# Convolution products kept by diagonal, row sums by accumulating transposes, squares on ScalarE

## The chip, the cores and the metric

The kernel runs on one core of one Trainium2 chip. A time is the device time of one execution in microseconds (us); the kernel before was run three times. The engines are TensorE (PE for its matmuls, PEld for its weight loads), VectorE (DVE), ScalarE (ACT), GpSimd (POOL) and SyncE (SP, which only issues DMAs here). Each works through its own instructions in order, and semaphores tie them together.

## The reference

The reference is a network of two layers on x of shape (16, 128, 256): each layer is a gated attention-like part and a gated feed-forward part. The change touches only the first part of the first layer, a long convolution over products of context rows. With 16 heads of 8 rows each and a sequence of 256:

```
kv = einsum('bhil,bhjl->bijhl', k, v)              # k = v = ctx: 8 x 8 products a head
y = irfft(rfft(kv, 2L) * rfft(ssm_kernel, 2L))[..., :L]
out = y + kv * D
out = einsum('bijhl,bhil->bjhl', out, q)           # q = layernorm(x): sum over i
x = x + tanh(g_xattn[0]) * out
```

Because k and v are the same array, product (i, j) equals product (j, i), so 36 of the 64 are distinct. Behind it follow a layer norm, a mixture of experts with 16 experts and top 2, an attention with a window mask over ids, and a feed-forward part with ternary weights.

## The kernel before, in words

**Data.** The sequence (256) lies on 128 partitions in two halves (k = 0, 1). CT holds the context, CT[:, k, h, :] being head h with 8 rows of 16 batches, 128 values; QT holds the normalised x in the same form. For a head, kv is (2 halves x 36 pairs x 16 batches); the convolution is a matmul of it with a Toeplitz matrix T of the head, whose result y (2 x 576 values) stands in three PSUM banks. `prod` holds y times q: 8 slots of 128 values for each half, and the sum over the 8 slots is the output of the head, which must also be turned from (sequence, row) to (row, sequence).

**Work of one head h**, by engine:
- GpSimd, `products(h)` (L1050 to L1063): 8 operations that multiply rows of CT, the i-th giving pairs (i, 0..i), into kv. Head 0 is done by VectorE instead (L1177 to L1182).
- TensorE, `conv(h)` (L611 to L628): 6 fp32 matmuls, which wait for kv of the head and for VectorE to have read the banks of head h-2.
- VectorE (L1207, L1209): 15 operations that multiply y with q into prod. For each row i, L1207 multiplies pairs (i, 0..i) by row i of q into slot i, and L1209 multiplies the pairs (i, 0..i-1) by rows 0..i-1 of q into column i of slots 0..i-1.
- Row sums: slots 4 to 7 are added to slots 0 to 3. VectorE does half 0 (L1220, 512 values) and the first 256 values of half 1 (L1221), GpSimd the last 256 values of half 1 (L1073).
- TensorE, `token_sum(h)` (L629 to L647): for each half 4 matmuls with the slot as stationary operand and the identity moving (L645), summed in PSUM; that adds the 4 slots and turns them. Ahead of it stand two transposes (L642) of the already normalised tile h-4.
- VectorE, one head later: residual into X (L1216), then the statistics of the next layer norm (L1159, L1160).
- GpSimd, behind every second head: `rsqrt` (L1033 to L1047), four small operations that turn the statistics of two tiles into scale and shift; ScalarE then normalises a tile (L429) and copies the transposed tile h-4 out of PSUM (L458).

**Order.** Every engine's order is written out by hand. TensorE does conv(h), then token_sum(h-1). VectorE does the products of head h, the residual of h-1, the row sums of h, the statistics of h-1. GpSimd does products(h+2), its row sum of h, and in odd heads from 3 on rsqrt for tiles h-3 and h-2. ScalarE, for tile t, waits for rstd2, normalises t, and for t from 2 to 13 waits for res1 of t+2 and copies tile t-2. Ahead of head 2, ScalarE normalises x for the first time and copies the transposed result into QT (L440), on which VectorE's first products wait.

## Time and profile before

| what | us |
|---|---|
| three runs | 648.13, 650.19 (median), 650.87 |
| span of the profiled execution | 637.7 |
| busy in the span: TensorE, VectorE, GpSimd, ScalarE | 559.4, 487.7, 286.1, 306.0 |

The median of the runs is 12.5 us above the span of the profiled execution, whose own time apart from its span is not listed; the span runs from the first to the last instruction. A line of a profile names the engine, the line of the kernel, the operation, and the tiles out<-in by name (AR is the large work area that holds T, kv and prod; PS is PSUM). In a timeline the first number is the start, the second the time until the last instruction of the row ended, and xN how many instructions were merged; what stands in brackets is the idle time ahead and what ended it. An fp32 matmul appears as two records.

### The profile page before, as it was taken

The page shows a single profiled execution, that of the slowest core. Times are in us where ns is not written, and L with a number is a line of the kernel's source. Part 1 is how long each engine was busy: PE and PEld are TensorE (multiplying, and loading weights), DVE is VectorE, ACT ScalarE, POOL GpSimd, SP SyncE. Part 2 cuts the span into 40 slices and gives each one's busy share as a digit, 9 for nine tenths or more (in the row PEclk, how much of TensorE's full clock was granted, in tenths as well). Part 3 has the DMA queues.
Part 4 walks back from the last instruction along what each step waited for, and adds up shares of the span by engine and source line. Part 5 has one row for each costly group of instructions (what it writes and reads, how often), then busy time and mean ns, then how long its engine had stood idle before and what let it go on. Part 6 is the DMA issues. An engine that isn't in the chain of part 4 may idle for free.

```text
span 637.7 us, 11255 instructions
## 1 busy us (share of the span) xinstructions
PE 559.4 (88%) x3628; PEld 422.6 (66%) x3658; DVE 487.7 (76%) x1234; ACT 306.0 (48%) x918; POOL 286.1 (45%) x383
## 2 busy tenths in 40 slices
PE   1898989975999999768897899998998987899996
PEld 1676767734788875346665687777786876785554
DVE  4899999199475442799878998899878978556764
ACT  2601111430333336446777666666786565534542
POOL 4889994215555533367436743475323423000000
PEclk9999999987899999977999999999999999899999
DMA  7990010641767673110000100013100000000001
GB/s 248 332 304 21 17 34 18 147 134 45 213 190 215 198 135 109 31 34 25 10 1 28 33 9 1 19 34 104 47 2 2 1 1 1 1 1 9 34 33 58
DMA packets 40208, 45.87 MB, mean 72 GB/s; under 512 B 11470, under 2 KB 33304, under 8 KB 40152
## 3 DMA queue, kind: packets, MB, share of 16 engines
q1 hardware_dynamic: 29176, 28.11, 14.9%
q0 software_dynamic: 3792, 10.36, 6.9%
q10 hardware_dynamic: 7184, 6.69, 3.1%
q8 instruction: 31, 0.51, 0.3%
q14 instruction: 25, 0.20, 0.1%
HBM read 32.67 MB, written 12.48 MB: 71 GB/s over the span
## 4 chain that ended last, share of the span: by engine, by line
PE 44%; DVE 35%; ACT 9%; issue 7%; POOL 2%; DMA 2%; DVEq 0%; SPq 0%; ACTq 0%; POOLq 0%
PE PS L754 7%; PE PS L851 6%; ACT WE L555 6%; PE PS L921 5%; DVE WE L1395 4%; DVE AR L1207 4%; DVE R L1488 3%; PE PS L820 3%; PE PS L772 3%; DVE R L1487 3%; DVE AR L1209 3%; PE PS L935 3%; DVE AR L1220 2%; DVE WE L1399 2%; PE PS L741 2%
## 5 line engine op out<-in xcount | busy, mean ns | idle before, releaser
L555 ACT ACTIVATE WE<-PS,R 128x128 f32<-128x128 f32 x256 | 90.0, 377 | 27.7 <-DVE R L1488 27.4
L1135 POOL TENSOR_TENSOR WE<-WE 64x512 f32<-64x512 f32 x32 | 43.1, 1345 | 128.5 <-issue 98.5
L820 PE MATMUL PS<-AR,WE 128*128 128x128 f32 x512 | 69.2, 279 | 8.9 <-ACT WE L555 4.9
L820 PEld LDWEIGHTS PS<-AR,WE 128*128 128x128 f32 x512 | 69.1, 196 | 3.2 <-issue 1.0
L625 PE MATMUL PS<-AR 128*128 128x336 f32 (+1 forms) x192 | 51.2, 418 | 13.1 <-DMA AR<-Z 13.1
L1099 POOL DMA_INDIRECT XN<-Xn,tok x47 | 44.7, 951 | 39.7 <-PE PS L741 32.0
L547 ACT ACTIVATE WE<-PS 128x1024 f32<-128x1024 f32 x32 | 32.8, 1024 | 58.7 <-PE PS L831 56.0
L429 ACT ACTIVATE XN<-X,shift,rstd 128x256 f32<-128x256 f32 x32 | 17.6, 593 | 79.7 <-POOL shift L1047 79.7
L555 ACT ACTIVATION_READ_ACCUMULATOR WE<-PS,R 128x1 f32 x256 | 55.4, 216 | 0.0
L1060 POOL TENSOR_TENSOR AR<-CT 128x32 f32<-128x32 f32 (+3 forms) x120 | 53.9, 484 | 1.9 <-PE PS L625 1.8
L625 PEld LDWEIGHTS PS<-AR 128*128 128x128 f32 x192 | 36.4, 196 | 23.5 <-issue 14.2
L754 PE MATMUL PS<-WE,XN 128*128 x188 | 51.0, 394 | 1.1 <-issue 0.5
L1488 DVE TENSOR_SCALAR R<-R 128x4 f32<-128x4 f32 x64 | 43.5, 679 | 2.2
L1487 DVE TENSOR_REDUCE R<-PS 128x4 f32<-128x512 f32 x64 | 43.4, 678 | 0.8 <-PE PS L820 0.6
L842 PEld LDWEIGHTS PS<-WE,AR 128*64 128x64 f32 x512 | 27.8, 138 | 24.3 <-issue 17.4
L1137 POOL TENSOR_TENSOR WE<-WE 64x512 f32<-64x512 f32 x32 | 42.6, 1330 | 2.5
L1110 POOL DMA_INDIRECT AR<-YG,slotB x32 | 32.1, 1003 | 25.0 <-DMA YG<-XN 15.8
L1395 DVE TENSOR_TENSOR WE<-PS,cf 128x512 f32<-128x512 f32 x64 | 41.0, 683 | 2.4 <-PE PS L809 2.4
L1359 DVE TENSOR_TENSOR XN<-XN,PS 128x128 f32<-128x128 f32 x47 | 13.5, 288 | 36.9 <-ACT XN L484 32.4
L1504 DVE TENSOR_TENSOR WE<-WE,R 128x1024 f32<-128x1024 f32 x32 | 39.2, 1225 | 1.1
L921 PE MATMUL PS<-XN,AR 128*128 128x512 f16 x160 | 37.5, 380 | 1.0 <-DVE WE L1524 1.0
L831 PE MATMUL PS<-cf,WE 128*128 128x128 f32 x256 | 34.8, 280 | 3.7 <-DVE WE L1504 2.8
(201 smaller groups left out, 1289.8 us busy)
## 6 DMA issues: line engine op xcount, KB each, us to landing
YG<-XN ACTq DMA_DIRECT2D x47, 128.0 KB, 3.3
X<-in_x SPq DMA_DIRECT2D x4, 512.0 KB, 5.9
AR<-Z SPq DMA_DIRECT2D x4, 512.0 KB, 9.9
WE<-in_Wd SPq DMA_DIRECT2D x1, 2048.0 KB, 13.4
Xn<-XN SPq DMA_DIRECT2D x16, 128.0 KB, 1.8
AR<-in_Wo SPq DMA_DIRECT2D x1, 2048.0 KB, 11.9
Xm<-X SPq DMA_DIRECT2D x32, 64.0 KB
X<-Xm SPq DMA_DIRECT2D x8, 256.0 KB, 3.8
```

The source lines that it names most:

```text
L555: ins = nc.scalar.activation(P[:, u % 2, i, :], bank(a)[:, b * 128:(b + 1) * 128], ACT.Exp, bias=nm[:, u % 2, i:i + 1], scale=SCALE, accum ...
L625: ins = mm(dst, T[:, h, (lo - k) * 128:(lo - k + 1) * 128], kv[:, h % 2, k, n0:n0 + n], start=(k == 0), stop=(k == lo))
L754: ins = mm(bank(2 + m % 2)[:, 0:2 * I], xgT[:, m % 2, k, :], WGU[:, k, bass.ds(e, 1), :].rearrange("p e c -> p (e c)"), start=(k == 0), st ...
L820: ins = mm(bank(a)[:, b * 128:(b + 1) * 128], Q[:, u % 2, a, b * 128:(b + 1) * 128], keys[:, 4 * g + b, :], start=False, stop=(b == 3))
L921: ins = mm(bank(2 + 2 * (n % 2) + z)[0:m, :], w[:, k, c * 128:c * 128 + m], xp[g % 2][q][:, k, :], start=(k == 0 and q == 0), stop=(k == D ...
L1060: ins = tt(kv[:, h % 2, :, pair(i) * B:(pair(i) + n) * B].rearrange("p k (j b) -> p k j b", b=B), c[:, :, 0:n * B].rearrange("p k (j b) -> ...
L1099: pool.indirect_dma_start(out=xg[:, n % 4, :], out_offset=None, in_=Xn, in_offset=bass.IndirectOffsetOnAxis(ap=tok[:, n:n + 1], axis=0)).t ...
L1135: tt(Q[64:128, u % 2, 0, :], ra[64:128, u % 2, :], rbm[64:128, u % 2, :], ALU.add).then_inc(s.q_r, 1)
L1137: tt(Q[0:64, u % 2, 1, :], ra[0:64, u % 2, :], rbm[0:64, u % 2, :], ALU.add).then_inc(s.q_r, 1)
L1395: ins = tt(dst[:, u % 2, :].rearrange("p (b s) -> p b s", b=4), bank(3).rearrange("p (b s) -> p b s", b=4), w.unsqueeze(1).to_broadcast([1 ...
L1487: link(red(mx[:, u % 2, h], bank(a).rearrange("p (i k) -> p i k", i=4), AX, ALU.max))
L1488: ts(nm[:, u % 2, h], mx[:, u % 2, h], -SCALE, None, ALU.mult).then_inc(s.max_ready, 1)
```

## The change

- Pairs are kept by diagonal: diagonal d holds the pairs (j, j+d) for j = 0..7-d, one after the other. Diagonal 0 are the squares. A product of a whole diagonal is then one operation on plain contiguous rows.
- GpSimd's `products(h)` (and VectorE's for head 0) have 7 operations, d = 1..7. The squares are a new `squares(h)` on ScalarE, with a semaphore kv_sq on which conv(h) waits.
- VectorE multiplies y with q in 8 operations: diagonal 0 by all of q into slot 0, and for each d both uses of the diagonal in one operation, by rows 0..7-d of q into slot d and by rows d..7 into slot 8-d. `both` builds the two-block patterns. Slots now hold another mix of terms, but their sum is the same.
- GpSimd's row sum is gone. token_sum adds slots 6 and 7 of half 1 as well (6 instructions instead of 4 there, slots 4 and 5 being added by VectorE as before), and all its instructions are transposes that accumulate.

```diff
@@ -42,8 +42,8 @@
     ACT = mybir.ActivationFunctionType
     AX = mybir.AxisListType.X
 
-    def pair(i):
-        return i * (i + 1) // 2
+    def diag(d):
+        return (d * HD0 - d * (d - 1) // 2) * B
 
     ctx = ExitStack()
     with ctx:
@@ -429,6 +429,15 @@
                 nc.scalar.activation(XN[:, t, :], X[:, t, :], ACT.Identity, bias=shift[:, t:t + 1],
                                      scale=rstd[:, t:t + 1]).then_inc(signal, 1)
 
+            def squares(h):
+
+                act.wait_ge(ctx_in[h // 4], 16)
+                if h >= 2:
+                    act.wait_ge(s.y_ready, h - 1)
+                nc.scalar.activation(kv[:, h % 2, :, 0:HD0 * B], CT[:, :, h, :], ACT.Square).then_inc(s.kv_sq, 1)
+
+            squares(0)
+            squares(1)
             for c in range(5):
                 if c < 4:
                     act.wait_ge(s.rstd1, 4 * c + 4)
@@ -439,6 +448,8 @@
                         act.wait_ge(s.x_xp, u + 1)
                         nc.scalar.activation(QT[:, :, 2 * u:2 * u + 2, :].rearrange("p k t n -> p t k n"),
                                              bank(6 + u % 2).rearrange("p (t k n) -> p t k n", t=2, k=DK), ACT.Copy).then_inc(s.x_T, 1)
+                        if u == 1 or u == 4:
+                            squares((2, 3)[u // 4])
             act.wait_ge(s.small, 16)
             nc.scalar.activation(tg[:, :], gt[:, :], ACT.Tanh).then_inc(s.tg_ready, 1)
 
@@ -451,6 +462,8 @@
                 nc.scalar.activation(shu[:, g % 2, :], bank(2 * (g % 2) + 1), ACT.Copy).then_inc(s.sh_copied, 1)
 
             for t in range(NT):
+                if t + 4 < NT:
+                    squares(t + 4)
                 act.wait_ge(s.rstd2, t + 1)
                 normalise(t, s.xn2)
                 if 2 <= t < NT - 2:
@@ -613,6 +626,7 @@
                     pe.wait_ge(s.kv_first, 1)
                 else:
                     pe.wait_ge(s.kv_ready, h)
+                pe.wait_ge(s.kv_sq, h + 1)
                 if h % 4 == 0:
                     pe.wait_ge(toep[h // 4], 16)
                 if h >= 2:
@@ -629,7 +643,6 @@
             def token_sum(t):
 
                 pe.wait_ge(s.prod_ready, t + 1)
-                pe.wait_ge(s.prod_pool, t + 1)
                 if t == 0:
                     pe.wait_ge(s.x_T, NT // 2)
                 if t >= 2:
@@ -640,10 +653,10 @@
                     pe.wait_ge(s.xn2, t - 3)
                     for k in range(DK):
                         tr(bank(6 + t % 2)[:, 256 + k * 128:256 + (k + 1) * 128], XN[:, t - 4, k * 128:(k + 1) * 128], ident)
-                for k in range(DK):
-                    for i in range(4):
+                for k, slots in enumerate(((0, 1, 2, 3), (0, 1, 2, 3, 6, 7))):
+                    for i in slots:
                         ins = mm(bank(6 + t % 2)[:, k * 128:(k + 1) * 128], prod[:, t % 2, k, i * 128:(i + 1) * 128], ident,
-                                 start=(i == 0), stop=(i == 3))
+                                 start=(i == 0), stop=(i == slots[-1]), is_transpose=True)
                 ins.then_inc(s.out_ready, 1)
 
             def shared_up(g):
@@ -1054,12 +1067,9 @@
                     pool.wait_ge(s.kv_first, 1)
                 if h >= 2:
                     pool.wait_ge(s.y_ready, h - 1)
-                for i in range(HD0):
-                    n = i + 1
-                    c = CT[:, :, h, :]
-                    ins = tt(kv[:, h % 2, :, pair(i) * B:(pair(i) + n) * B].rearrange("p k (j b) -> p k j b", b=B),
-                             c[:, :, 0:n * B].rearrange("p k (j b) -> p k j b", b=B),
-                             c[:, :, i * B:(i + 1) * B].unsqueeze(2).to_broadcast([128, DK, n, B]), ALU.mult)
+                for d in range(1, HD0):
+                    n = (HD0 - d) * B
+                    ins = tt(kv[:, h % 2, :, diag(d):diag(d) + n], CT[:, :, h, 0:n], CT[:, :, h, d * B:], ALU.mult)
                 ins.then_inc(s.kv_ready, 1)
 
             rsqrt(0, 4, s.ln1_stats, 1, s.rstd1, True)
@@ -1069,9 +1079,6 @@
             for h in range(NT):
                 if h + 2 < NT:
                     products(h + 2)
-                pool.wait_ge(s.prod_raw, h + 1)
-                tt(prod[:, h % 2, 1, POOL_SUM:512], prod[:, h % 2, 1, POOL_SUM:512], prod[:, h % 2, 1, 512 + POOL_SUM:1024],
-                   ALU.add).then_inc(s.prod_pool, 1)
                 if h % 2 and h >= 3:
                     rsqrt(h - 3, 2, s.ln2_stats, h - 1, s.rstd2, True)
             rsqrt(NT - 2, 2, s.ln2_stats, NT, s.rstd2, True)
@@ -1165,6 +1172,11 @@
                 return ts(dst, X[:, t, :], mv[:, t, 0:1], rstd[:, t:t + 1], ALU.subtract, ALU.mult)
 
 
+            def both(first, step, n):
+
+                (part, parts), (half, halves) = first.ap[0], first.ap[1]
+                return bass.AP(first.tensor, first.offset, [[part, parts], [half, halves], [step, 2], [1, n]])
+
             nc.vector.memset(zk[:, :], 0.0).then_inc(s.zk_set, 1)
             dve.wait_ge(s.ssm, 32)
             tt(zk[:, 127:128], zk[:, 127:128], dsb[:, :], ALU.add).then_inc(s.zk_d, 1)
@@ -1174,11 +1186,9 @@
                     stats(t, None, s.ln1_stats if t == 4 * c + 3 else None)
                 if c == 0:
                     dve.wait_ge(ctx_in[0], 16)
-                    for i in range(HD0):
-                        n = i + 1
-                        ins = tt(kv[:, 0, :, pair(i) * B:(pair(i) + n) * B].rearrange("p k (j b) -> p k j b", b=B),
-                                 CT[:, :, 0, 0:n * B].rearrange("p k (j b) -> p k j b", b=B),
-                                 CT[:, :, 0, i * B:(i + 1) * B].unsqueeze(2).to_broadcast([128, DK, n, B]), ALU.mult)
+                    for d in range(1, HD0):
+                        n = (HD0 - d) * B
+                        ins = tt(kv[:, 0, :, diag(d):diag(d) + n], CT[:, :, 0, 0:n], CT[:, :, 0, d * B:], ALU.mult)
                     ins.then_inc(s.kv_first, 1)
             dve.wait_ge(s.ident_in, 16)
             dve.wait_ge(s.const, 16)
@@ -1194,19 +1204,18 @@
                         dve.wait_ge(s.x_T, h // 2 + 1)
                     if h >= 2:
                         dve.wait_ge(s.out_ready, h - 1)
-                    pr = prod[:, h % 2, :, :].rearrange("p k (i j b) -> p k i j b", i=HD0, j=HD0)
-                    q = QT[:, :, h, :].rearrange("p k (i b) -> p k i b", b=B)
+                    pr, q = prod[:, h % 2, :, :], QT[:, :, h, :]
                     p = 3 * (h % 2)
-                    for i in range(HD0):
-                        if i <= 5:
-                            y = bank(p, 2)[:, :, pair(i) * B:(pair(i) + i + 1) * B]
+                    tt(pr[:, :, 0:HD0 * B], bank(p, 2)[:, :, 0:HD0 * B], q, ALU.mult)
+                    for d in range(1, HD0):
+                        n = (HD0 - d) * B
+                        if d <= 2:
+                            y = bank(p, 2)[:, :, diag(d):diag(d) + n]
                         else:
-                            o = (pair(i) - PA) * B
-                            y = bank(p + 2)[:, 0:2 * PB * B].rearrange("p (k n) -> p k n", k=2)[:, :, o:o + (i + 1) * B]
-                        y = y.rearrange("p k (j b) -> p k j b", b=B)
-                        ins = tt(pr[:, :, i, 0:i + 1, :], y, q[:, :, i, :].unsqueeze(2).to_broadcast([128, DK, i + 1, B]), ALU.mult)
-                        if i:
-                            ins = tt(pr[:, :, 0:i, i, :], y[:, :, 0:i, :], q[:, :, 0:i, :], ALU.mult)
+                            o = diag(d) - PA * B
+                            y = bank(p + 2)[:, 0:2 * PB * B].rearrange("p (k n) -> p k n", k=2)[:, :, o:o + n]
+                        ins = tt(both(pr[:, :, d * 144:d * 144 + n], 1024 - 272 * d, n),
+                                 y.unsqueeze(2).to_broadcast([128, DK, 2, n]), both(q[:, :, 0:n], d * B, n), ALU.mult)
                     ins.then_inc(s.prod_raw, 1)
                 t = h - 1
                 if 0 <= t < NT:
@@ -1218,7 +1227,7 @@
                     dve.wait_ge(s.prod_raw, h + 1)
 
                     tt(prod[:, h % 2, 0, 0:512], prod[:, h % 2, 0, 0:512], prod[:, h % 2, 0, 512:1024], ALU.add)
-                    tt(prod[:, h % 2, 1, 0:POOL_SUM], prod[:, h % 2, 1, 0:POOL_SUM], prod[:, h % 2, 1, 512:512 + POOL_SUM],
+                    tt(prod[:, h % 2, 1, 0:DVE_SUM], prod[:, h % 2, 1, 0:DVE_SUM], prod[:, h % 2, 1, 512:512 + DVE_SUM],
                        ALU.add).then_inc(s.prod_ready, 1)
                 if 0 <= t < NT:
                     dve.wait_ge(s.res1, t + 1)
```

ScalarE in the middle of the stage; AR<-CT are the squares, XN<-X,shift,rstd is the normalisation, QT<-PS the copy. Before:

```order
L429 ACTIVATE XN<-X,shift,rstd 128x256 [waits rstd2]
L458 ACTIVATE QT<-PS 128x2x128 [waits res1]
L429 ACTIVATE XN<-X,shift,rstd 128x256 [waits rstd2]
L458 ACTIVATE QT<-PS 128x2x128 [waits res1]
L429 ACTIVATE XN<-X,shift,rstd 128x256 [waits rstd2]
```

and now:

```order
L437 ACTIVATE AR<-CT 128x2x128 [waits y_ready,ctx1]
L429 ACTIVATE XN<-X,shift,rstd 128x256 [waits rstd2]
L471 ACTIVATE QT<-PS 128x2x128 [waits res1]
L437 ACTIVATE AR<-CT 128x2x128 [waits y_ready,ctx2]
L429 ACTIVATE XN<-X,shift,rstd 128x256 [waits rstd2]
```

The squares of head t+4 stand ahead of the normalisation of tile t, behind the copy of the tile before.

VectorE, one head from its first product to the statistics, now (AR<-PS,QT are the products, AR<-AR the row sums); before, the first eight rows were the fifteen of L1207 and L1209:

```order
L1209 TENSOR_TENSOR AR<-PS,QT 128x2x128
L1217 TENSOR_TENSOR AR<-PS,QT 128x2x2x112
L1217 TENSOR_TENSOR AR<-PS,QT 128x2x2x96
L1217 TENSOR_TENSOR AR<-PS,QT 128x2x2x80
L1217 TENSOR_TENSOR AR<-PS,QT 128x2x2x64
L1217 TENSOR_TENSOR AR<-PS,QT 128x2x2x48
L1217 TENSOR_TENSOR AR<-PS,QT 128x2x2x32
L1217 TENSOR_TENSOR AR<-PS,QT 128x2x2x16
L1225 SCALAR_TENSOR_TENSOR X<-PS,tg,X 128x256
L1229 TENSOR_TENSOR AR<-AR 128x512
L1230 TENSOR_TENSOR AR<-AR 128x256
```

The residual and the sums stand where they stood.

TensorE, one head in the middle of the stage (PS<-cf,AR is the token sum, PS<-AR the convolution of the next head). Before:

```order
L642 MATMUL PS<-cf,XN 128x128 x2
L645 MATMUL PS<-cf,AR 128x128 x8
L625 MATMUL PS<-AR 128x336
L625 MATMUL PS<-AR 128x240
L625 MATMUL PS<-AR 128x336 x2
L625 MATMUL PS<-AR 128x240 x2
```

and now:

```order
L655 MATMUL PS<-cf,XN 128x128 x2
L658 MATMUL PS<-cf,AR 128x128 x10
L639 MATMUL PS<-AR 128x336
L639 MATMUL PS<-AR 128x240
L639 MATMUL PS<-AR 128x336 x2
L639 MATMUL PS<-AR 128x240 x2
```

Only the count of the token sum's instructions and their mode differ.

## Rows read from the trace of the kernel before

**Rows 1.** The page: span of the profiled execution.
```profile
span 637.7 us, 11255 instructions
```

**Rows 2.** 50 to 70 us: length; busy PE, PEld, DVE, ACT, POOL; clock; DMA share, GB/s.
```profile
50.00:70.00 20.00, 18.62 (x112) 15.19 (x111) 19.90 (x75) 3.10 (x7) 18.48 (x40) 1.00 0.08 27
```

**Rows 3.** Waits between 20 and 108 us: total us, times, longest.
```profile
PE PS L642 <- DVE AR L1221: 6.6, 11, 1.2
```

**Rows 4.** Timeline: start, duration; first product of heads 2 and 15.
```profile
32.69 0.32 DVE L1207 TENSOR_TENSOR AR<-PS,QT 128x32 f32<-128x32 f32 x2 [0.28 <-PE PS L625]
...
106.52 0.30 DVE L1207 TENSOR_TENSOR AR<-PS,QT 128x32 f32<-128x32 f32 x2
```

**Rows 5.** Timeline of VectorE over two heads.
```profile
64.61 1.05 DVE L1220 TENSOR_TENSOR AR<-AR 128x512 f32<-128x512 f32 x1
65.59 0.41 DVE L1221 TENSOR_TENSOR AR<-AR 128x256 f32<-128x256 f32 x1
65.92 0.41 DVE L1159 BATCH_NORM_STATS2 st<-X 128x6 f32<-128x256 f32 x1
66.48 0.32 DVE L1207 TENSOR_TENSOR AR<-PS,QT 128x32 f32<-128x32 f32 x2
...
68.96 0.42 DVE L1207 TENSOR_TENSOR AR<-PS,QT 128x256 f32<-128x256 f32 x1
69.29 0.38 DVE L1209 TENSOR_TENSOR AR<-PS,QT 128x224 f32<-128x224 f32 x1
69.59 0.48 DVE L1216 SCALAR_TENSOR_TENSOR X<-PS,tg,X 128x256 f32<-128x256 f32 x1
69.98 1.27 DVE L1220 TENSOR_TENSOR AR<-AR 128x512 f32<-128x512 f32 x1
...
72.03 0.41 DVE L1159 BATCH_NORM_STATS2 st<-X 128x6 f32<-128x256 f32 x1
```

**Rows 6.** Timeline, start of the stage, all engines.
```profile
23.82 1.04 PE L606 MATMUL PS<-cf,XN 128*128 128x128 f32 x8
...
25.35 0.69 DVE L1220 TENSOR_TENSOR AR<-AR 128x512 f32<-128x512 f32 x1
25.40 1.23 POOL L1073 TENSOR_TENSOR AR<-AR 128x256 f32<-128x256 f32 x1 [0.40 <-DVE AR L1209]
...
25.96 0.95 DVE L1221 TENSOR_TENSOR AR<-AR 128x256 f32<-128x256 f32 x1
...
29.57 3.08 PE L625 MATMUL PS<-AR 128*128 128x336 f32 x12
...
32.80 3.50 POOL L1060 TENSOR_TENSOR AR<-CT 128x32 f32<-128x32 f32 x8 [1.83 <-PE PS L625]
```

**Rows 7.** Timeline of GpSimd, TensorE and ScalarE beside rows 5.
```profile
65.20 0.54 POOL L1035 TENSOR_SCALAR rstd<-mv 128x2 f32<-128x2 f32 x1
66.33 1.95 PE L645 MATMUL PS<-cf,AR 128*128 128x128 f32 x16
67.27 0.60 ACT L429 ACTIVATE XN<-X,shift,rstd 128x256 f32<-128x256 f32 x1 [8.25 <-POOL shift L1047]
67.78 0.36 ACT L458 ACTIVATE QT<-PS 128x256 f32<-128x256 f32 x1
68.04 0.59 ACT L429 ACTIVATE XN<-X,shift,rstd 128x256 f32<-128x256 f32 x1
68.12 3.08 PE L625 MATMUL PS<-AR 128*128 128x336 f32 x12
```

**Rows 8.** Groups by line and form, 20 to 108 us: total us, mean ns.
```profile
L1060 POOL TENSOR_TENSOR AR<-CT 128x256 f32<-128x256 f32 x14 | 10.0, 712 | 0.0
```

**Rows 9.** Two stretches, columns as rows 2; the clock is third from the end.
```profile
24.00:26.00 2.00, 1.04 (x10) 0.83 (x9) 1.97 (x7) 2.00 (x5) 1.60 (x3) 1.00 1.14 296
126.00:128.00 2.00, 2.00 (x5) 0.94 (x5) 1.27 (x4) 0.43 (x2) 0.00 (x0) 0.55 0.97 161
```

**Rows 10.** Timeline of TensorE ahead of 126 us.
```profile
122.39 3.74 PE L673 MATMUL PS<-Wr,QT 128*128 128x16 f32 x32 [0.74 <-ACT QT L464]
```

More of the change, by code:

```diff
@@ L24 @@
 FFN_SCALE = 24
-POOL_SUM = 256
+DVE_SUM = 256
 PARTNER = [(i + 16) % 32 for i in range(32)]
@@ L280, in flamingo_kernel @@
         s.kv_first = sem("kv_first")
+        s.kv_sq = sem("kv_sq")
         s.kv_ready = sem("kv_ready")
@@ L284, in flamingo_kernel @@
         s.prod_ready = sem("prod_ready")
-        s.prod_pool = sem("prod_pool")
         s.sh_dn = sem("sh_dn")
```

## Prediction

> **What bounds the kernel now.** I read the page first: the span is 637.7 us [rows 1], and the three timed runs stand at 648.13 to 650.87, median 650.19, so about 12.5 us lie around the profiled span. The change works on one stage only, the 16 heads of the convolution, so the rest of the reading is of that stage, from about 20 to 114 us. The view of stretches shows VectorE busy 19.90 of 20 us there, TensorE 18.62 and GpSimd 18.48 [rows 2]: three engines are near full, and the view of waits has to say which one paces. It says that TensorE waits for VectorE's row sums (L1221), 11 times between 20 and 108 us [rows 3]; VectorE has no such wait of any size. So VectorE paces the stage. Head 2's products start at 32.69 and head 15's at 106.52 [rows 4]: 73.83 us for 13 heads, 5.68 us a head.
>
> The timeline of one head on VectorE [rows 5] tells what the 5.68 are made of. Fifteen products L1207/L1209 from 66.48 to 69.59: 3.11 us. The residual L1216 from 69.59 to 69.98: 0.39. The two row sums: from 64.61 to 65.92 = 1.31 in one head and from 69.98 to 72.03 = 2.05 in the next. The statistics from 65.92 to 66.48: 0.56. That makes 5.37 and 6.11, in turn. The sums alternate because GpSimd interferes: where GpSimd does a two-input operation on SBUF at the same time, L1220 takes 1.05 or 1.27; the first one, at 25.35, for which GpSimd was just free (its L1073 starts at 25.40, behind it), gave way to L1221 after 0.61 [rows 6]. L1221 takes 0.33 (65.59 to 65.92) when undisturbed. Clean sums are 0.61 + 0.33 = 0.94, so GpSimd costs VectorE 0.37 and 1.11 in turn, 0.74 a head.
>
> **The change part by part.**
> *Products on VectorE.* Fifteen instructions become eight, over the same 2048 elements (256 + 448 + 384 + ... + 64). The 256-element L1207 holds VectorE from 68.96 to 69.29, 0.33 us [rows 5]. With 15a + 2048b = 3.11 and a + 256b = 0.33: b = 1.03 ns an element, a = 0.067 us an instruction. Seven fewer save 0.47: 2.64 a head. The trace has no write that alternates between two distant blocks per half, as the new form does. Lower bound 2.6 (free); upper bound 3.1 (all gained is lost in the longer patterns). L1209 already writes with a jump after each 16 elements and costs no more than L1207, so I take 2.67.
> *Row sums.* VectorE's two stay. GpSimd's L1073 goes (1.23 where VectorE's L1220 and L1221 are in its way [rows 6]), and its quarter is added up on TensorE instead.
> *Token sum on TensorE.* Before: 8 matmuls, which the trace shows as 16 passes, from 66.33 to the next convolution at 68.12 [rows 7], 0.112 each, 1.79 in all. After: 10 instructions as transposes. The fp32 transposes L606 of the start take 1.04 for 8 with the tail of the last one [rows 6]; that tail is 1.95 - 1.79 = 0.16 for L645, so (1.04 - 0.16) / 8 = 0.11 each. So 1.1 instead of 1.79, 0.7 saved. The trace has no accumulating transpose: bounds 0.11 and 0.224 each (two passes); I take the L606 price. TensorE then needs 2.9 (convolution) + 1.1 + about 0.25 (the two transposes of L642) = 4.3 a head, and is not the bound at 4.9.
> *Products on GpSimd.* Eight become seven, the one of 256 elements goes: 0.71 [rows 8] less the overlap of starts, from 3.5 [rows 6] to about 2.85 a head. With the sum gone too, GpSimd is at 2.85 plus half of a 1.75 us rsqrt group (below), 3.7 to 3.9 a head: not the bound by itself.
> *Squares on ScalarE.* 16 more operations of 128x256. Nearest rows: 0.36 (L458, from PSUM) and 0.60 (L429, with bias and scale) [rows 7]; I take 0.42 and keep both ends. ScalarE is idle most of the time, so their length costs nothing, but their place does. The convolution of head h now waits for squares(h), and in ScalarE's order squares(h) stands behind the normalisation of tile h-5 and the copy of h-7. The normalisation waits for GpSimd's rsqrt group, which GpSimd does every second head behind products. That closes a loop over two heads: convolution of an odd head h-2 to GpSimd's next products, 3.23 (29.57 to 32.80 [rows 6]); products 2.85; rsqrt group from 65.20 to the normalisation at 67.27 = 2.07, of which 0.3 is a delay by VectorE's sum, so 1.77; normalisation 67.27 to 67.78 = 0.51; copy to 68.04 = 0.26; squares 0.42 and a signal of 0.05 [rows 7]. Sum 9.09. VectorE's sums must fall into it: products take GpSimd 2.85 and VectorE 2.67 + 0.39 until its sums, so the sums (0.94) land on the rsqrt group. With them the loop is 9.1 to 10.0, likelier the upper part: 9.8.
> *VectorE's own demand* is 2.67 + 0.39 + 0.94 + 0.56 = 4.56 a head, 9.1 for two, plus what GpSimd's last small product makes it wait (0 to 0.3).
> So two heads take max(9.1 to 9.7, 9.1 to 10.0): I take 9.8, 4.9 a head against 5.68.
>
> The skill's rule on this: the Trainium skill, "SBUF — State Buffer", section "Who interferes with whom", says that a VectorE instruction with two SBUF inputs and a GpSimd instruction that reads SBUF exclude each other for the whole instruction. By that rule the trace's 1.05 and 1.27 are a 0.6 behind somebody else's operation, and the changed products, with one input in PSUM, are never held up; a fair split of bandwidth instead would leave about half of the 0.74 in place (0.37 a head, 5 us over the stage).
>
> *The sum.* 13 heads by (5.68 - 4.9) = 10.1. Before head 2: token sum 0 is 0.7 shorter, two squares on ScalarE's start-up path take back up to 0.6: 0.1 to 0.4, say 0.3. Behind head 15's products start: products 0.44, sums 0.37 (the even pattern), token sum 0.7, 1.5 in all. Saved: 11.9. What follows the stage (logits, routing, experts) waits for its last token sum and not for a DMA or another engine, so it moves up whole. Profiled span 637.7 - 11.9 = 625.8; time 650.19 - 11.9 = 638.3.
>
> **The rivals.**
> 1. *The ScalarE loop does not close* (squares come early enough). Then VectorE alone paces at 4.6 to 4.7: 13 x 1.03 + 1.8 = 15.2, 635.0. For it: the loop without collisions is 9.09, equal to VectorE's 9.1. Against: the collisions are nearly forced by the phases.
> 2. *Accumulated transposes are not cheaper than matmuls.* 10 x 0.224 = 2.24, TensorE 2.9 + 2.24 + 0.25 = 5.4 and it becomes the bound: 13 x 0.28 = 3.6 minus nothing at the ends, 646.6. For it: no such instruction in the trace. Against: L606 shows 8 records for the 8 transposes of two tiles, L645 16 for 8 matmuls.
> 3. *The diagonal form is slow on VectorE*: 3.1 or a little more instead of 2.67, 5.0 to 5.1 a head plus waits, 5.2: 13 x 0.48 + 1.1 = 7.3, 642.9.
> 4. *Slower: the clock of TensorE drops in this stage.* Place: the convolutions and token sums. TensorE is less busy than before (4.3 of 4.9 with 1.35 of it transposes, against 5.0 of 5.68). At 1.2 GHz a head costs 8.6: 13 x (8.6 - 5.68) = 38, 688. It decides once the granted clock averages under 4.3 / 5.68 = 0.76. For it: in 126 to 128 us the granted clock is 0.55, behind 32 matmuls with only 16 columns (L673) [rows 9, 10]. Against: from 24 to 26 us TensorE does little but 128-column transposes, and is busy 1.04 of 2 us, at clock 1.00 [rows 9], and after the change no stretch without a convolution is longer than 2.2 us. The Trainium skill, "TensorE: Matmul & The Clock Gate", Part 4 (PE-mode transpose), holds that transposes do not count as busy for the clock; that speaks for this rival, and if it decides the time is the 688 above. The rows bear it out only where little columns follow transposes.
>
> **How the numbers follow.** Forecast 0.62; rival 1 0.14; rival 2 0.07; rival 3 0.10; rival 4 0.05; other 0.02. Predicted 638.3. The forecast's own range is 635.5 to 641 (two heads 9.4 to 10.1, ends and run spread of a microsecond); rival 1 and its low end (4.6 and clean ends) reach 633, rival 3 643 to 644.5. Range 633 to 644.5. About 0.5% (3.25 us) is what a measurement here can tell from no change: faster, under 646.9, holds forecast, rivals 1 and 3 and a third of rival 2, 0.88; the same 0.07; slower 0.05.
>
> **What would show it.** Head 2 to head 15 on VectorE in 64 us instead of 73.8; eight products in 2.6 to 2.7; L1229 near 0.69 more often than 1.05; ten transposes in 1.1; TensorE waiting for ScalarE's squares in every second head by 0.5 to 1 us and VectorE for TensorE behind it. Wrong if VectorE runs without gaps (rival 1), if transposes show two records or 0.2 us each (2), products over 3 us (3), or a granted clock under 0.9 between 30 and 100 us (4).

## The result: 1.9% faster in the repeated pairs, 2.8% in the first

| measurement | before, median | changed, median | ratio, 95% interval |
|---|---|---|---|
| first, 4 runs each | 650.53 | 631.92 | 0.9724 (0.9650 to 0.9798) |
| repeat a, 23 and 6 runs | 646.06 | 634.41 | 0.9809 (0.9776 to 0.9842) |
| repeat b, 11 and 6 runs | 647.89 | 633.48 | 0.9812 (0.9758 to 0.9865) |

The ratio compares only the fast runs of each kernel (not those more than 1.5% above its fastest), so it is not quite the quotient of the medians. The first measurement says 18.6 us less and lies below the predicted range (631.92 against 633 to 644.5); the ratios of the two repeats say about 12 us less, where 11.9 had been worked out. Both have to be explained.

The page of the changed kernel's profile:

```profile
span 631.3 us, 10981 instructions
PE 558.4 (88%) x3562; PEld 417.0 (66%) x3562; DVE 470.8 (75%) x1121; ACT 311.0 (49%) x934; POOL 264.7 (42%) x352
```

VectorE has lost 16.9 us of work, GpSimd 21.4, ScalarE has gained 5.0. The profiled execution took 633.53 us, 2.2 more than its span.

The last residual of the stage on VectorE, before and then changed (start, duration):

```profile
113.81 0.48 DVE L1216 SCALAR_TENSOR_TENSOR X<-PS,tg,X 128x256 f32<-128x256 f32 x1 [1.87 <-PE PS L645]
```

```profile
100.49 0.48 DVE L1225 SCALAR_TENSOR_TENSOR X<-PS,tg,X 128x256 f32<-128x256 f32 x1 [1.44 <-PE PS L658]
```

In this pair of profiles the stage ends 13.3 us earlier, but the span is only 6.4 shorter. The rest went behind the stage, where the clock of TensorE was lower (below).

Two heads in the middle of the changed stage, from the timeline, all engines:

```profile
61.86 3.15 PE L639 MATMUL PS<-AR 128*128 128x336 f32 x12 [0.96 <-issue]
62.45 0.47 DVE L1225 SCALAR_TENSOR_TENSOR X<-PS,tg,X 128x256 f32<-128x256 f32 x1
...
65.04 0.42 DVE L1209 TENSOR_TENSOR AR<-PS,QT 128x256 f32<-128x256 f32 x1 [0.50 <-PE PS L639]
65.06 1.26 PE L658 MATMUL PS<-cf,AR 128*128 128x128 f32 x10
65.15 2.95 POOL L1072 TENSOR_TENSOR AR<-CT 128x224 f32<-128x224 f32 x7 [1.05 <-PE PS L639]
...
66.15 3.08 PE L639 MATMUL PS<-AR 128*128 128x336 f32 x12
67.70 0.47 DVE L1225 SCALAR_TENSOR_TENSOR X<-PS,tg,X 128x256 f32<-128x256 f32 x1
68.09 0.69 DVE L1229 TENSOR_TENSOR AR<-AR 128x512 f32<-128x512 f32 x1
68.18 0.67 POOL L1048 TENSOR_SCALAR rstd<-mv 128x2 f32<-128x2 f32 x1
...
69.02 0.43 DVE L1166 BATCH_NORM_STATS2 st<-X 128x6 f32<-128x256 f32 x1
...
69.59 0.42 DVE L1209 TENSOR_TENSOR AR<-PS,QT 128x256 f32<-128x256 f32 x1
...
70.38 0.60 ACT L429 ACTIVATE XN<-X,shift,rstd 128x256 f32<-128x256 f32 x1 [6.73 <-POOL shift L1060]
...
71.15 0.41 ACT L437 ACTIVATE AR<-CT 128x256 f32<-128x256 f32 x1
...
71.65 3.15 PE L639 MATMUL PS<-AR 128*128 128x336 f32 x12 [0.96 <-issue]
```

Products on VectorE: 65.04 to 67.70, 2.66 us (before 3.11 [rows 5]). Sums: 68.09 to 69.02, 0.93 (before 1.31 and 2.05). Ten transposes: 65.06 to the next convolution at 66.15, 1.09 (before 1.79 [rows 7]). The convolution at 61.86 to the one at 71.65: 9.79 us for two heads. Both of these stood idle 0.96 us, which the profile books as "issue": what the second waits for is ScalarE's square at 71.15, done at 71.56.

### The profile page after: what moved, and what is told of

Its sections match the earlier page's. It is cut to its first block, busy times and chain, and to the rows that moved or that the text cites. A ratio compares the mean times of both kernels' runs of the same rounds, so it can differ in the third digit from the quotient of the medians.

```text
span 631.3 us, 10981 instructions
## 1 busy us (share of the span) xinstructions
PE 558.4 (88%) x3562; PEld 417.0 (66%) x3562; DVE 470.8 (75%) x1121; ACT 311.0 (49%) x934; POOL 264.7 (42%) x352
## 3 DMA queue, kind: packets, MB, share of 16 engines
q0 software_dynamic: 3792, 10.36, 7.0%
## 4 chain that ended last, share of the span: by engine, by line
PE 55%; DVE 24%; ACT 10%; issue 7%; POOL 1%; DMA 1%; DVEq 0%; SPq 0%; ACTq 0%; POOLq 0%
PE PS L767 7%; ACT WE L568 6%; PE PS L864 5%; PE PS L934 5%; PE PS L639 5%; PE PS L833 4%; DVE WE L1404 4%; PE PS L785 3%; DVE R L1497 3%; PE PS L948 3%; DVE R L1496 2%; PE PS L658 2%; PE PS L844 2%; PE PS L855 2%; PE PS L754 2%
## 5 line engine op out<-in xcount | busy, mean ns | idle before, releaser
L833 PEld LDWEIGHTS PS<-AR,WE 128*128 128x128 f32 x512 | 72.6, 205 | 3.8 <-issue 1.0
L833 PE MATMUL PS<-AR,WE 128*128 128x128 f32 x512 | 72.2, 287 | 0.0
L1072 POOL TENSOR_TENSOR AR<-CT 128x224 f32<-128x224 f32 (+6 forms) x105 | 46.8, 482 | 12.1 <-PE PS L639 12.1
L855 PEld LDWEIGHTS PS<-WE,AR 128*64 128x64 f32 x512 | 27.3, 136 | 23.8 <-issue 16.9
L1497 DVE TENSOR_SCALAR R<-R 128x4 f32<-128x4 f32 x64 | 40.9, 639 | 2.2
L1217 DVE TENSOR_TENSOR AR<-PS,QT 128x448 f32<-128x448 f32 (+6 forms) x112 | 38.4, 414 | 0.0
```

What stands on the lines that cost most here:

```text
L833: ins = mm(bank(a)[:, b * 128:(b + 1) * 128], Q[:, u % 2, a, b * 128:(b + 1) * 128], keys[:, 4 * g + b, :], start=False, stop=(b == 3))
L1072: ins = tt(kv[:, h % 2, :, diag(d):diag(d) + n], CT[:, :, h, 0:n], CT[:, :, h, d * B:], ALU.mult)
L1497: ts(nm[:, u % 2, h], mx[:, u % 2, h], -SCALE, None, ALU.mult).then_inc(s.max_ready, 1)
```

## The experiments

Twelve runs, in three groups of four, each group on one chip; the kernel before ran beside each. "us a head" is read in each kernel's profile from the second to the fifteenth residual of VectorE, 13 heads. A ratio is to the kernel before, run beside it on the same chip.

| kernel | us a head | ratio, 95% interval |
|---|---|---|
| before (first profile, and ctl) | 5.68, 5.67 | ctl 0.9999 (0.9971 to 1.0027) |
| the change (three profiles) | 4.79 | 0.9809, 0.9812 |
| plain | 5.31 | 0.9993 (0.9957 to 1.0028) |
| sum_only (two) | 5.01, 5.02 | 0.9795 (0.9754 to 0.9837), 0.9849 (0.9788 to 0.9909) |
| diag_only | 5.53 | 0.9996 (0.9959 to 1.0032) |
| poolsum | 5.20 | 0.9890 (0.9845 to 0.9935) |
| sq_pool | 4.78 | 0.9777 (0.9727 to 0.9828) |
| sq_early (two) | 4.53 | 0.9720 (0.9677 to 0.9763), 0.9746 (0.9695 to 0.9798) |
| sq_start | 4.53 | 0.9751 (0.9696 to 0.9805) |

**ctl, aft, aft_b: the same pair again.** No edit; the question is the 6 us between the stage and the first measurement.

ctl, expected: 

> The kernel before, unchanged, under another name: what its time is beside its own span and granted clock. The profile before had a span of 637.7 us at a mean granted clock of 0.971, the timed runs a median of 650.5. Theory 1 (the profiled execution of before was one at a high clock; its ordinary ones are about 10 us longer through the clock alone): spans of 645 to 650 at a mean clock of 0.95 to 0.96, what lies around the span is 2.2 us as in the changed kernel's profiled run, and the convolution stage is again 5.68 us a head. Theory 2 (12.5 us lie around the span of before and something of it went with the change): a span near 638 with a time near 650. Ratio to before 1.00 in both.

aft, expected: 

> The changed kernel once more, on the same chip as the others of this call. Theory 1 (the stage gives 12 to 13.5 us, all else is the clock granted behind it, which differs from execution to execution): two heads 9.8 us as in its first profile, ratio 0.975 to 0.985, spans that fall on one line with the mean granted clock. Theory 2 (the change has a lasting second effect of 5 us behind the stage): ratio 0.970 to 0.975 again, and at equal granted clock a span 18 us below before.

aft_b, expected: 

> The changed kernel again, with the kernel before beside it on this chip: how far the ratio moves between measurements of the same pair. So far 0.9724 (0.965 to 0.9798; four runs of each) and 0.9809 (0.9776 to 0.9842). If the stage's 12 us are the whole effect: 0.980 to 0.983. If the first measurement was the true one: 0.970 to 0.975.

Measured: what lies around a span is 1.8 us in every run of the kernel before, 2.2 in every run of the changed one, not 12.5. So the profiled execution of before, 637.7 + 1.8 = 639.5 us, was faster than all 63 later runs of that kernel (640.61 to 655.43, mean 646.7). Theory 1 holds in the main: the pace of the stage repeats to 0.01 us a head, and the ratio is 0.981 both times; theory 2 falls. Most of the spread goes with the clock. Over the 63 runs the time goes with the mean granted clock of the run (0.944 to 0.971) at 4.5 us for 0.01, correlation -0.87; over the changed kernel's 12 it is 4.9 us for 0.01, correlation -0.88. At equal clock of 0.962 the two lines give 646.8 and 633.8, 13.0 us apart. The clock is not all of it: the first profile of before and ctl's both have a mean clock of 0.971, with spans of 637.7 and 640.4 us, and by the line an execution at 0.971 takes 642.8 us, not 639.5.

The pace repeats, the end of the stage does not. Its last residual starts at 100.49 us in the changed kernel's first profile, at 103.30 in aft and at 102.16 in aft_b, against 113.81 and 113.72 before. The first token sum of aft, and TensorE's granted clock around it (third number from the end):

```profile
29.11 2.37 PE L658 MATMUL PS<-cf,AR 128*128 128x128 f32 x10 [0.78 <-ACT QT L449]
```

```profile
28.00:32.00 4.00, 3.22 (x16) 2.79 (x14) 2.85 (x10) 0.88 (x3) 0.53 (x3) 0.63 1.03 290
```

In the changed kernel's first profile the same ten transposes start at 27.95 and take 1.28, with the clock at 1.00. In aft the clock is down to 0.50, the lower level of 1.2 GHz, from 30 to 32 us, in aft_b from 28 to 30; the token sum and the convolution behind it take 1.7 and 1.4 us longer by it, and the rest of the difference is a later start of the token sum (29.11 and 28.17). TensorE had done 16 short transposes with idle times between them before the fall. plain and poolsum show the same fall. The seven profiles without squares between ScalarE's first copies (before, ctl, sum_only twice, diag_only, sq_pool, sq_start) do not; of the seven with them, four do. In these seven TensorE stands idle 1.25 to 1.27 us ahead of the last transposes of the start, instead of 0.96. That speaks for the squares as a cause, but no run tests it.

In the first profiles, three stretches behind the stage, of before and then of the changed kernel (length, busy PE, PEld, DVE, ACT, POOL, clock, DMA share, GB/s):

```profile
112.00:160.00 48.00, 36.83 (x200) 26.26 (x200) 32.19 (x129) 12.41 (x20) 14.96 (x19) 0.83 0.44 111
160.00:300.00 140.00, 127.87 (x661) 93.52 (x663) 86.83 (x237) 61.52 (x190) 71.18 (x78) 0.94 0.49 129
300.00:637.00 337.00, 305.99 (x2272) 232.25 (x2300) 268.81 (x509) 208.85 (x661) 112.88 (x102) 0.99 0.07 21
```

```profile
99.00:147.00 48.00, 37.47 (x190) 26.17 (x189) 30.99 (x126) 11.05 (x17) 13.20 (x16) 0.78 0.41 100
147.00:287.00 140.00, 127.77 (x671) 93.80 (x669) 87.32 (x239) 60.95 (x186) 71.28 (x78) 0.95 0.50 132
287.00:631.00 344.00, 315.57 (x2304) 237.10 (x2300) 268.50 (x510) 209.00 (x665) 113.78 (x104) 0.97 0.06 20
```

The same work of VectorE (268.81 and 268.50 us busy in the last stretch) takes 337 us at a clock of 0.99 and 344 at 0.97. That is where 7 of the stage's 13.3 us stayed in this pair of profiles. What decides in which execution the clock falls behind the stage stays open; it falls in both kernels. From the last residual to the end of the span, the fourteen profiles take 523.9 to 537.3 us and lie within 2.2 us of one line over the mean clock (4.2 us for 0.01), old pairs and new alike: no second effect of the change of 5 us is there.

**sq_early: open the loop through ScalarE.** Each square one place further ahead in ScalarE's order:

```diff
-                if t + 4 < NT:
-                    squares(t + 4)
+                if t == 0:
+                    squares(4)
+                if t + 5 < NT:
+                    squares(t + 5)
```

Expected: 

> The changed kernel with each square one place further ahead in ScalarE's order (squares of head t+5 ahead of the normalisation of tile t, not t+4). Theory of the loop over two heads (odd convolution, GpSimd products, rsqrt, normalise, copy, squares, next odd convolution; 9.8 us): the loop opens, VectorE alone sets the pace at 4.56 to 4.7 us a head, the 0.96 us idle of TensorE ahead of every second convolution goes, 13 x 0.2 = 2.5 to 4 us less than the changed kernel. Rival (TensorE's idle time is slack and VectorE's own work with GpSimd in its way sets 4.9): no change of the pace. The stage read from the profile decides; the ratio may hide it in the clock.

Again, expected: 

> The changed kernel with squares one place ahead, again on another chip: 4.53 us a head was read, ratio 0.972 (0.9677 to 0.9763). Expected 0.972 to 0.975 if opening the loop is worth what the stage shows (13 x 0.26 = 3.4 us, 0.5%, against the changed kernel's 0.981: 0.976), 0.970 if the first ratio holds.

The timeline of sq_early, one head (POOL, PE and DVE):

```profile
59.38 2.96 POOL L1074 TENSOR_TENSOR AR<-CT 128x224 f32<-128x224 f32 x7
...
60.42 3.08 PE L641 MATMUL PS<-AR 128*128 128x336 f32 x12
...
62.14 0.47 DVE L1227 SCALAR_TENSOR_TENSOR X<-PS,tg,X 128x256 f32<-128x256 f32 x1
62.53 0.68 DVE L1231 TENSOR_TENSOR AR<-AR 128x512 f32<-128x512 f32 x1
63.13 0.42 DVE L1232 TENSOR_TENSOR AR<-AR 128x256 f32<-128x256 f32 x1
```

TensorE's convolution has no idle time ahead of it any more, VectorE's sums are not held up in the heads read (62.53 to 63.47, 0.94), and each head takes 4.51 to 4.55 us: the 4.56 that was worked out as VectorE's own demand. The loop theory holds and the rival falls. The ratio is 0.972 and 0.975, about 5 us (0.006 to 0.009) under the changed kernel. Of that, 13 x 0.26 = 3.4 is the stage's pace, and the last residual at 97.11 is 3.4 ahead of the changed kernel's 100.49; the remaining 1 to 2 are within the intervals. Neither profile of sq_early has the fall of the clock at the start. By the ratios this kernel is faster than both.

**sq_start: the squares of the start.** Squares of heads 2 and 3 behind ScalarE's first copies instead of between them; else as sq_early.

```diff
-                        if u == 1 or u == 4:
-                            squares((2, 3)[u // 4])
+            squares(2)
+            squares(3)
```

Expected: 

> As sq_early, and the squares of heads 2 and 3 behind all of ScalarE's first copies, not between them. Theory (two squares at 0.31 us of issue each stand on the start-up path of ScalarE, which the first token sum waits for): the first token sum starts 0.6 us earlier relative to ScalarE's first normalisation, 4.53 a head unchanged, time 0 to 1 us less than sq_early. Rival (that path has slack): no difference.

The first token sum of sq_early's second profile and of sq_start, counted from ScalarE's normalisation at 17.07 and 17.00:

```profile
28.13 1.28 PE L660 MATMUL PS<-cf,AR 128*128 128x128 f32 x10 [0.78 <-ACT QT L449]
```

```profile
27.44 1.28 PE L660 MATMUL PS<-cf,AR 128*128 128x128 f32 x10 [0.79 <-ACT QT L449]
```

0.62 us earlier, as expected; in the ratio (0.9751 beside 0.9746) so little can't be seen.

**plain: the token sum as plain matmuls.**

```diff
-                                 start=(i == 0), stop=(i == slots[-1]), is_transpose=True)
+                                 start=(i == 0), stop=(i == slots[-1]))
```

Expected: 

> The changed kernel with the token sum as plain fp32 matmuls of the same ten slots, not transposes. If transposes are half the price (0.11 and 0.22 us an instruction): ten cost 2.24 instead of 1.12, TensorE needs 5.4 us a head and sets the pace: 5.4 to 5.5 us a head, the stage 7 to 8 us longer than in the changed kernel. Rival (transposes save nothing of weight): 4.9 a head as before it.

```profile
61.53 2.40 PE L658 MATMUL PS<-cf,AR 128*128 128x128 f32 x20
63.76 3.08 PE L639 MATMUL PS<-AR 128*128 128x336 f32 x12
...
66.89 2.40 PE L658 MATMUL PS<-cf,AR 128*128 128x128 f32 x20
```

Ten matmuls leave 20 records and take 2.23 us (61.53 to 63.76), 0.223 each; ten transposes leave 10 and take 1.09. TensorE has no idle time left and repeats after 5.36 us. No gain of the change is left in the ratio (0.9993, interval 0.9957 to 1.0028): without the mode of transposition TensorE takes back most of what VectorE saves in pace. Of the 4.8 us that 13 x 0.37 still promise, the start of the stage (its first residual at 32.51 against 29.93) ate 2.6 in this profile, of which the fall of the clock there is some 1.7 (the first token sum takes 3.93 us to the next convolution, not 2.23), and the last head another 1.5 (5.68 against 4.19). The stage ends only 1.0 us earlier than before.

**sum_only: only the row sum moved, old pairs.** The kernel before without L1073 and with the ten transposes.

Expected: 

> The kernel before with one part of the change: GpSimd's row sum is gone and the token sum is ten accumulating transposes; pairs, products and squares stay as they were. Theory (GpSimd's sum costs VectorE 0.74 us a head through SBUF, TensorE gets 0.7 shorter): VectorE needs 3.11 + 0.39 + 0.94 + 0.56 = 5.0 a head, 5.0 to 5.2 with what GpSimd's products still hold up, against 5.68: the stage 7 to 9 us shorter, ratio about 0.986 to 0.989. Rival (the delays of VectorE's sums come from GpSimd's products as much as from its sum): 5.3 to 5.4 a head, 4 to 5 us.

Again, expected: 

> The kernel before with only the row sum moved to ten transposes, again, beside the two kernels below on one chip: 5.0 a head was read, ratio 0.9795 (0.9754 to 0.9837), as low as the whole change's 0.981. If that was no accident: 0.978 to 0.983. If the whole change is truly better by the 0.2 us a head that the profiles show (2.9 us over the stage): 0.984 to 0.986.

```profile
60.12 0.47 DVE L1212 SCALAR_TENSOR_TENSOR X<-PS,tg,X 128x256 f32<-128x256 f32 x1
60.51 0.68 DVE L1216 TENSOR_TENSOR AR<-AR 128x512 f32<-128x512 f32 x1
61.11 0.41 DVE L1217 TENSOR_TENSOR AR<-AR 128x256 f32<-128x256 f32 x1
61.45 0.41 DVE L1155 BATCH_NORM_STATS2 st<-X 128x6 f32<-128x256 f32 x1
...
65.12 0.47 DVE L1212 SCALAR_TENSOR_TENSOR X<-PS,tg,X 128x256 f32<-128x256 f32 x1
```

5.00 a head, sums 0.94: with GpSimd's sum gone its products no longer hold up VectorE's sums either. The rival (5.3 to 5.4) falls. VectorE's own work is as before except for the sums, so this run shows what GpSimd's sum cost VectorE: the 0.74 us a head of the prediction, 0.67 of it in the pace. This part alone is worth 10.6 us by the means of 12 and 63 runs (636.1 against 646.7), the whole change 12.3: it is most of the gain. The 0.2 us a head between the two (2.9 us) is in the profiles, though their stages end only 1.5 apart on average (103.35 and 103.64 against 100.49, 103.30 and 102.16), and the ratios, 0.9795 and 0.9849 around 0.981, do not tell them apart.

**diag_only: only the diagonals.** Eight products on VectorE, squares and row sum on GpSimd, plain token sum of eight.

Expected: 

> Only the diagonal form of the pairs: eight products a head on VectorE, squares as an eighth product on GpSimd, GpSimd's row sum and the plain eight matmuls of the token sum as in the kernel before. Theory (an instruction's 0.067 us, seven fewer): VectorE's work falls by 0.47 a head, its sums stay held up by GpSimd: 5.68 - 0.47 = 5.2 a head, the stage 6 us shorter, ratio 0.990. Rival (with shorter products on VectorE, GpSimd with 3.5 + 0.8 + 0.87 = 5.2 a head of its own and its waits becomes the bound): 5.4 to 5.6, ratio 0.995 to 0.999.

Timeline of GpSimd:

```profile
61.21 0.72 POOL L1078 TENSOR_TENSOR AR<-AR 128x256 f32<-128x256 f32 x1
61.89 4.14 POOL L1067 TENSOR_TENSOR AR<-CT 128x256 f32<-128x256 f32 x8
66.00 0.72 POOL L1078 TENSOR_TENSOR AR<-AR 128x256 f32<-128x256 f32 x1
66.80 0.22 POOL L1043 TENSOR_SCALAR rstd<-mv 128x2 f32<-128x2 f32 x1
...
68.44 4.14 POOL L1067 TENSOR_TENSOR AR<-CT 128x256 f32<-128x256 f32 x8
72.54 0.72 POOL L1078 TENSOR_TENSOR AR<-AR 128x256 f32<-128x256 f32 x1
```

GpSimd runs without a gap, 11.33 us for two heads (61.21 to 72.54): its eight products take 4.14, since VectorE's sums now fall among them. The rival holds, with a pace of 5.53: a shorter VectorE alone gives 2 us in the pace and nothing that the ratio shows (0.9996, interval 0.9959 to 1.0032), because GpSimd is the next bound.

**poolsum: the change with GpSimd's row sum put back.**

Expected: 

> The changed kernel with GpSimd's row sum put back (the token sum is eight transposes and waits for it); diagonals and squares on ScalarE as in the change. Theory of contention: VectorE's L1229/L1230 are held up again, 5.2 to 5.4 a head against 4.9, the stage 5 to 7 us longer than in the changed kernel. Rival (without contention the squares' loop alone sets the pace): 4.9 to 5.0.

```profile
62.33 0.73 POOL L1085 TENSOR_TENSOR AR<-AR 128x256 f32<-128x256 f32 x1
62.36 1.24 DVE L1234 TENSOR_TENSOR AR<-AR 128x512 f32<-128x512 f32 x1
63.53 0.41 DVE L1235 TENSOR_TENSOR AR<-AR 128x256 f32<-128x256 f32 x1
...
65.98 0.40 ACT L438 ACTIVATE AR<-CT 128x256 f32<-128x256 f32 x1
...
66.49 3.15 PE L640 MATMUL PS<-AR 128*128 128x336 f32 x12 [1.18 <-issue]
```

GpSimd starts 0.03 us ahead of VectorE, and VectorE's sum takes 1.17 (62.36 to 63.53) instead of 0.60: it stands for the 0.6 us that GpSimd still has to go. The pace is the 5.2 of the theory, but this timeline does not show that contention makes it. The convolution at 66.49 stood idle 1.18 us and waits for ScalarE's square, done at 66.38, and GpSimd's sum now stands on that loop: convolution (at 56.13) to GpSimd's products 3.29, products to the sum 2.91, sum to the rsqrt group 0.81, to the normalisation 2.07, to the square 0.77, to the convolution 0.51, in all 10.36 for two heads, 5.18 a head. So it is the rival's loop that sets the pace, made longer by GpSimd's own 0.8 us of sum. VectorE waits 0.51 us for TensorE in every second head; what contention would cost without the loop, poolsum can't tell (sum_only does).

**sq_pool: squares back on GpSimd, all else as the change.**

Expected: 

> The changed kernel with the squares back on GpSimd, as an eighth product there (VectorE for head 0), and no squares on ScalarE. Theory of the loop through ScalarE: with the squares on GpSimd (3.5 + 0.9 = 4.4 us a head of its own) no convolution waits for ScalarE, and VectorE sets 4.6 to 4.8 a head: 1 to 4 us less than the changed kernel. Rival (GpSimd near its limit holds up VectorE's sums more): 4.9 to 5.1, no gain or a loss of 2 us.

```profile
71.65 8.30 POOL L1065 TENSOR_TENSOR AR<-CT 128x256 f32<-128x256 f32 x16
80.03 0.22 POOL L1041 TENSOR_SCALAR rstd<-mv 128x2 f32<-128x2 f32 x1
80.34 0.72 POOL L1044 TENSOR_TENSOR rstd<-rstd,mhalf 128x2 f32<-128x2 f32 x1
81.14 0.24 POOL L1050 TENSOR_SCALAR shift<-mv 128x2 f32<-128x2 f32 x1
81.52 0.20 POOL L1053 TENSOR_TENSOR shift<-shift,rstd 128x2 f32<-128x2 f32 x1
81.67 3.67 POOL L1065 TENSOR_TENSOR AR<-CT 128x256 f32<-128x256 f32 x6
```

GpSimd has no gap (10.02 us for two heads, from 71.65 to 81.67), and VectorE has none either: it is busy 19.83 of the 20 us from 70 to 90, waits for nobody, and its sums take 1.29 (78.19 to 79.48) and 1.50 (83.09 to 84.59) instead of 0.94. The two hold each other up, and together they set a pace of 5.0 late in the stage; on average 4.78 a head, as the change with its loop. Neither expectation is quite met: the loop is gone and the average is as the first had it, but GpSimd holds up VectorE's sums as the second had it. With the squares one place further ahead on ScalarE, sq_early gets 4.53; as placed in the change, moving them off GpSimd gained nothing.

## Why the prediction was right about the kernel and wrong about the time

*What bounds the kernel* (VectorE, 5.68 a head): right; ctl read 5.67.

*Products on VectorE*, taken at 2.67: 2.66. The 1.03 ns an element and 0.067 us an instruction hold for the two-block form; rival 3 is out.

*Row sums*, taken at 0.94 clean: 0.93 and 1.07 in turn, right.

*Token sum*, taken at 1.1: 1.09; plain shows what rival 2 would have been (5.4 forecast a head, 5.36 read).

*The loop of ScalarE*: convolution to GpSimd's products 61.86 to 65.15 = 3.29 (3.23); products to the rsqrt group at 68.18 = 3.03 (2.85); to the normalisation at 70.38 = 2.20 (1.77 without delay; L1048 took 0.67 behind VectorE's sum); to the square at 71.15 = 0.77 (0.77); to the convolution at 71.65 = 0.50 (0.47). Sum 9.79, forecast 9.8. It was not there from the start: the first four of the 13 heads took 4.51 to 4.55 us, the fifth and sixth 4.92 and 4.55, and only from then on every second head took 5.25, since GpSimd and ScalarE began with slack. That gives 4.79 over the stage where the sum took 4.9: 1.4 us more saved than forecast. sq_early shows that it was the loop.

*The sum*, 11.9: the means of 63 and 12 runs differ by 12.3, and the two repeated ratios of 0.981 say 12.3 us too. Right, but in part by luck. Where the clock stayed up at the start, the stage's end moved 13.3, the 1.4 of the loop above more than forecast; in aft and aft_b it moved 10.4 and 11.6 (against ctl), since the fall of the clock at the start, for which the sum has no term, took 1.7 and 1.4 back and the stage started later.

*Rival 4*: the clock was 1.00 from 34 to 100 us in all fourteen profiles, with the transposes in the stage; it did not decide. But the argument against it, that no stretch without a convolution would be longer than 2.2 us, is wrong for the start of the stage: in the changed kernel's first profile none runs from 23.61 to 29.07. Just there the clock fell to 0.50 in two of its three profiles, under the 0.9 between 30 and 100 us that the prediction named as the sign of this rival.

**The step that failed** is the first one, "about 12.5 us lie around the profiled span", and with it the term of the range, "ends and run spread of a microsecond". The 12.5 were 1.8 us around the span and 10.7 us by which the profiled execution was faster than the median of the timed runs. Of the 10.7, the line over the clock gives 3.9; 3.5 are the first median's distance from the later mean, and 3.3 the profile's distance below the line, and these two stay unexplained. So the forecast put a difference in work (11.9, read off the profile) on a median whose executions differ among themselves by 10 us and more, most of it with the clock, and gave that scatter one microsecond. The baseline was 650.19 where 63 runs have a mean of 646.7; from there the same 11.9 gives 634.8, and the changed kernel's later 12 runs have 634.4.

What stays open is why the first measurement lies so far out: 650.53 is 3.8 above the later mean of its kernel, 631.92 is 2.5 below the other's, and so 18.6 came of a difference of 12.3. Medians of four drawn at random from the later 63 and 12 runs are 12.2 us apart on average, with a standard deviation of 2.3, and 18.6 or more in fewer than 1 of 200 draws: the scatter of the later runs allows it, but it would be a rare accident. The mean clock does not explain it for the changed kernel: its first four runs, at 0.951 to 0.972, lie 0.6 to 3.5 us below the line of the later twelve. The clocks of the first four runs of before, and the chip, are not on record. Nothing in the twelve experiments shows a second effect of the change.

## What to carry to other kernels

Compare the median of the timed runs with the span of the profile before anything else: a gap of 12 us, where each later run had 2, was scatter between executions, and belongs in the range. When work is handed to an idle engine, its length costs nothing but its place in that engine's order may: here 0.4 us of squares behind a normalisation closed a loop over four engines, and one place further ahead was worth more than 3 us. When three engines are near full, a relief for one is worth what the next one leaves: the diagonals alone gave nothing that could be measured, the whole change with plain matmuls nothing either, the row sum moved with transposes gave most of the gain by itself (ratios 0.9795 and 0.9849), and the whole change 1.9%. Test the parts alone: one of the three was worth nearly all.

## What the runs showed of the hardware

An fp32 transpose that accumulates in PSUM costs TensorE 0.11 us for 128x128, a plain fp32 matmul with the same operands 0.223 (1.09 and 2.23 for ten, at a granted clock of 1.00). At 0.50, in aft and aft_b, ten of the transposes took 2.16 until the next convolution started.

An operation of VectorE with two inputs in SBUF and one of GpSimd with its inputs there hold each other up: in poolsum VectorE's sum, started 0.03 us behind GpSimd's, took 1.17 us instead of 0.60, and in diag_only GpSimd's eight products took 4.14, not the 3.5 of rows 6, where VectorE's sums fell among them. The Trainium skill, "SBUF — State Buffer", section "Who interferes with whom", states this as an exclusive lock that is held for the whole instruction; the 0.6 us of poolsum agree.

From 34 us on the stage kept clock 1.00 although some 1.35 of each 4.8 us of a head were transposes, beside 2.9 us of matmuls. At the start of the stage, behind 16 transposes without a convolution, it fell to 0.50 in four of fourteen profiles (aft, aft_b, plain, poolsum) and stayed at 1.00 in ten. The Trainium skill, "TensorE: Matmul & The Clock Gate", Part 4 (PE-mode transpose), says that transposes do not count as busy in the same way; the middle of the stage shows nothing of that, and the falls at the start fit it without showing it.

A mean granted clock that differs by 0.01 between two executions of these kernels goes with 4.5 to 4.9 us of time (63 runs of before, 12 of the changed kernel).
